# Attention of a vision block on 8 cores: masked head-by-slot context rows, a scatter ahead of the projection, and small VectorE operations on other engines

### What is the reference?

```python
def block2(hs):                          # hs = layernorm(h), per image 37 x 192
    normed = ln(hs, g1, b1)
    scores = sigmoid(normed @ Wr + br)
    idx = top_k(-scores, 6)              # attn_mask: the 6 lowest scores
    q, kk, v = heads(normed @ Wq + bq), heads(normed @ Wk + bk), heads(normed @ Wv + bv)  # 12 heads of 16
    ctx = softmax(q @ kk.T / 4) @ v
    attn_out = ctx @ Wo + bo
    w = scores / (scores.sum() + 1e-6)
    pooled = w @ normed
    mix_out = (normed + scores[:, None] * pooled) @ Wm + bm
    h = hs + where(attn_mask, attn_out, mix_out)
    n2 = ln(h, g2, b2)
    return h + gelu(n2 @ W1 + bf1) @ W2 + bf2
```

### What was edited?

Rows of the contexts are now (head, slot) pairs with the width on the free axis: the operands of the product of probabilities and values are swapped. VectorE masks them once with a constant (`own`), writing `ctx2`. One product with the transposed `sel`, repeated for every head, sums heads and scatters to tokens at once (`scatter`); ScalarE copies the result, and the projection yields token rows. The mixed rows are added in PSUM by a product with the identity, so VectorE takes the moments of layer norm 3 straight from PSUM, and ScalarE copies `h3`. The mix becomes two products (identity, and shared scores with the row of `bm`). The bias of keys, the copy of the mix's input and the laying out of `spread` move from VectorE to ScalarE, and `unrouted` to GpSimd; the gathered queries get bias and head mask in one operation for each half. The orders of all engines change accordingly.

```diff
--- before.py
+++ after.py
...
-        qk2, vm2 = spent(GT, G, 2 * E), sb("vm2", [MIXP, G, 2 * E])
+        qk2, m2 = spent(GT, G, 2 * E), sb("m2", [MIXP, G, E])
+        v2 = sb("v2", [GT, G, E])
         k2_t = sb("k2_t", [EH + 3, G, 2, GT])
-        q2 = sb("q2", [EH, G, 2, GS])
         q2_heads = sb("q2_heads", [EH + 3, G, 2, HS[0]])
         exp2, probs2 = spent(HS[0], G, 2 * GT), spent(HS[0], G, 2 * GT)
         negmax2, den2, den2_inv = (sb(n, [HS[0], G, 2]) for n in ("negmax2", "den2", "den2_inv"))
-        probs2_t, own = spent(GT, G, 2 * HS[0]), spent(EH, G, 2 * HS[0])
-        ctx2_t = sb("ctx2_t", [EH + 1, G, 2, WIDE])
-        attn2 = sb("attn2", [WIDE, G, E])
+        probs2_t = spent(GT, G, 2 * HS[0])
+        ctx2, ctx2_t = sb("ctx2", [HS[0], G, 2, EH + 1]), sb("ctx2_t", [EH + 1, G, 2, GT])
...
+            def keep_mask(g):
+                n = ROWS[g]
+                pool.wait_ge(less_done, g + 1)
+                pool.wait_ge(tied_done, g + 1)
+                pool.tensor_scalar(unrouted[0:n, g:g + 1], n_less[0:n, g:g + 1], n_tied[0:n, g:g + 1], float(SEL),
+                                   ALU.add, ALU.is_ge).then_inc(unrouted_ready, 1)
...
             normed(0)
             normed(1)
+            keep_mask(0)
             ln2(2)
+            keep_mask(1)
             softmax_2(0)
             softmax_2(1)
             merge(0)
             merge(1)
             ln3(0)
+            keep_mask(2)
...
+            def copy_m2(g):
+                n = ROWS[g]
+                act.wait_ge(vm2_done, g + 1)
+                act.wait_ge(v2_ready, g + 1)
+                if g == 0:
+                    act.wait_ge(m_padded, 1)
+                act.copy(m2[0:n, g], bank(VM_BANK, n, E, E)).then_inc(m2_ready, 1)
+
+            def bias_k2(g):
+                n = ROWS[g]
+                act.wait_ge(k2_turned, g + 1)
+                act.wait_ge(ld_vecs, 16)
+                for k in range(2):
+                    act.activation(k2_t[0:EH, g, k, 0:n], y_bank(g, EH, k * n, n), ACT.Identity, bias=bk[:, k:k + 1]).then_inc(k2t_ready, 1)
+
+            def lay_spread(g):
+                n = ROWS[g]
+                act.wait_ge(share_done, g + 1)
+                if g == 0:
+                    act.wait_ge(padded, PADS)
+                act.activation(spread[0:n, g, 0:n], mine[0:n, g, 0:n], ACT.Copy, scale=share[0:n, g:g + 1]).then_inc(spread_ready, 1)
+
+            def copy_h3(g):
+                n = ROWS[g]
+                act.wait_ge(stats3_done, g + 1)
+                act.copy(h3[0:n, g], y_bank(g, n, SCAT_AT, E)).then_inc(h3_copied, 1)
+
             def copy_selt(g):
                 n = ROWS[g]
-                act.wait_ge(q2_ready, g + 1)
-                act.copy(sel_t[:, g, 0:n], x_bank(g, WIDE, SELT_AT, n)).then_inc(selt_copied, 1)
+                act.wait_ge(q2h_ready, 2 * (g + 1))
+                act.copy(sel_t[0:HS[g], g, 0:n], x_bank(g, HS[g], SELT_AT, n)).then_inc(selt_copied, 1)
...
-            def copy_attn2(g):
-                act.wait_ge(ao_done, g + 1)
-                act.copy(attn2[:, g], x_bank(g, WIDE, AO_AT, E)).then_inc(attn2_copied, 1)
+            def copy_ctx2(g):
+                n = ROWS[g]
+                act.wait_ge(scat_done, g + 1)
+                act.copy(ctx2_t[:, g, :, 0:n], x_bank(g, EH + 1, 0, 2 * n).rearrange("p (k t) -> p k t", k=2)).then_inc(ctx2_copied, 1)
...
             round_n2(1)
             copy_ctx1(1, 2)
+            copy_m2(0)
             copy_qk2(1)
-            keep_unrouted(0)
+            bias_k2(0)
+            lay_spread(0)
             copy_selt(0)
             round_n2(2)
+            lay_spread(1)
+            keep_unrouted(0)
+            bias_k2(1)
             copy_selt(1)
             exp_score(2)
             exp_2(0)
+            copy_m2(1)
             exp_2(1)
             copy_qk2(2)
             keep_unrouted(1)
             copy_p2(0)
             copy_p2(1)
+            bias_k2(2)
+            copy_m2(2)
             copy_selt(2)
-            copy_attn2(0)
-            copy_attn2(1)
+            lay_spread(2)
+            copy_ctx2(0)
+            copy_ctx2(1)
             exp_2(2)
+            copy_h3(0)
+            copy_h3(1)
             copy_p2(2)
             round_n3(0)
             round_n3(1)
+            keep_unrouted(2)
             load_gelu()
-            copy_attn2(2)
+            copy_ctx2(2)
             gelu(0, 0)
-            keep_unrouted(2)
             gelu(0, 1)
             gelu(0, 2)
             gelu(0, 3)
             gelu(0, 4)
             gelu(0, 5)
+            copy_h3(2)
             round_n3(2)
...
-                    dve.wait_ge(padded, PADS)
-                dve.tensor_scalar(sel[0:n, g, 0:SLOTS[g]], cst("slot", n)[:, 0:SLOTS[g]], n_less[0:n, g:g + 1], n_tied[0:n, g:g + 1],
+                s = SLOTS[g]
+                dve.tensor_scalar(sel[0:n, g, 0:HC * s].rearrange("p (h s) -> p h s", h=HC), cst("slot", n)[:, 0:s].unsqueeze(1).broadcast_to([n, HC, s]), n_less[0:n, g:g + 1], n_tied[0:n, g:g + 1],
                                   ALU.subtract, ALU.is_equal).then_inc(sel_ready, 1)
-                dve.tensor_scalar(unrouted[0:n, g:g + 1], n_less[0:n, g:g + 1], n_tied[0:n, g:g + 1], float(SEL),
-                                  ALU.add, ALU.is_ge).then_inc(unrouted_ready, 1)
 
             def share_scores(g):
                 n = ROWS[g]
...
                 dve.reciprocal(total_inv[0:n, g:g + 1], total_e[0:n, g:g + 1]).then_inc(total_inv_done, 1)
                 dve.wait_ge(total_inv_done, g + 1)
                 dve.tensor_tensor(share[0:n, g:g + 1], score[0:n, g:g + 1], total_inv[0:n, g:g + 1], ALU.mult).then_inc(share_done, 1)
-                dve.wait_ge(share_done, g + 1)
-                dve.scalar_tensor_tensor(out=spread[0:n, g, 0:n], in0=mine[0:n, g, 0:n], scalar=share[0:n, g:g + 1], in1=ident[0:n, 0:n],
-                                         op0=ALU.mult, op1=ALU.add).then_inc(spread_ready, 1)
-
-            def copy_vm2(g):
+
+            def bias_v2(g):
                 n = ROWS[g]
                 dve.wait_ge(vm2_done, g + 1)
                 if g == 0:
                     dve.wait_ge(ld_more_rows, 16)
-                    dve.wait_ge(vm_padded, 1)
-                dve.tensor_tensor(vm2[0:n, g], bank(VM_BANK, n, 0, 2 * E), bv_none[0:n], ALU.add).then_inc(vm2_copied, 1)
-
-            def bias_k2(g):
-                n = ROWS[g]
-                dve.wait_ge(k2_turned, g + 1)
-                dve.tensor_tensor(k2_t[0:EH, g, :, 0:n], y_bank(g, EH, 0, 2 * n).rearrange("p (k t) -> p k t", k=2),
-                                  bk.unsqueeze(2).broadcast_to([EH, 2, n]), ALU.add).then_inc(k2t_ready, 1)
+                dve.tensor_tensor(v2[0:n, g], bank(VM_BANK, n, 0, E), bv[0:n], ALU.add).then_inc(v2_ready, 1)
+
 
             def q2_by_head(g):
                 s = SLOTS[g]
                 dve.wait_ge(gather_done, g + 1)
-                dve.tensor_tensor(q2[:, g, :, 0:s], x_bank(g, EH, GATHER_AT, 2 * s).rearrange("p (k s) -> p k s", k=2),
-                                  bq.unsqueeze(2).broadcast_to([EH, 2, s]), ALU.add).then_inc(q2_ready, 1)
-                dve.wait_ge(q2_ready, g + 1)
-                wide = [EH, 2, HC, s]
-                dve.tensor_tensor(q2_heads[0:EH, g, :, 0:HC * s].rearrange("p k (h s) -> p k h s", h=HC), q2[:, g, :, 0:s].unsqueeze(2).broadcast_to(wide),
-                                  cst("headq", EH).unsqueeze(1).unsqueeze(3).broadcast_to(wide), ALU.mult).then_inc(q2h_ready, 1)
+                wide = [EH, HC, s]
+                for k in range(2):
+                    dve.scalar_tensor_tensor(out=q2_heads[0:EH, g, k, 0:HC * s].rearrange("p (h s) -> p h s", h=HC),
+                                             in0=x_bank(g, EH, GATHER_AT + k * s, s).unsqueeze(1).broadcast_to(wide), scalar=bq[:, k:k + 1],
+                                             in1=cst("headq", EH).unsqueeze(2).broadcast_to(wide), op0=ALU.add, op1=ALU.mult).then_inc(q2h_ready, 1)
 
             def max_2(g):
                 n, s = ROWS[g], HS[g]
...
                 dve.wait_ge(exp2_ready, 2 * (g + 1))
                 dve.reciprocal(den2_inv[0:s, g], den2[0:s, g]).then_inc(den2_inv_ready, 1)
 
-            def own_ctx2(g):
-                s = SLOTS[g]
+            def mask_ctx2(g):
+                hs = HS[g]
                 dve.wait_ge(pv2_done, g + 1)
-                wide = [EH, 2, HC, s]
-                mine2 = own[:, g, 0:2 * HC * s].rearrange("p (k h s) -> p k h s", k=2, h=HC)
-                dve.tensor_tensor(mine2, y_bank(g, EH, 0, 2 * HC * s).rearrange("p (k h s) -> p k h s", k=2, h=HC),
-                                  cst("head", EH).unsqueeze(1).unsqueeze(3).broadcast_to(wide), ALU.mult).then_inc(own_done, 1)
-                dve.wait_ge(own_done, g + 1)
-                dve.tensor_reduce(ctx2_t[0:EH, g, :, 0:s], mine2.rearrange("p k h s -> p k s h"), AX_X, ALU.add).then_inc(ctx2_ready, 1)
-
-            def residual2(g):
-                n = ROWS[g]
```

(140 more changed lines are left out.)

28 lines of the change are left out of this document (9 added, 19 removed).

### What does the profiler show before the change?

One profiled execution on the slowest core, in us unless ns is written; L12 is line 12 of the kernel. 1 busy time (PEld: TensorE's weight loads), 2 busy tenths in 40 slices (PEclk: granted clock), 3 DMA queues, 4 the chain that ended last, 5 costly groups with the idle time before them and its releaser, 6 DMA issues.

```text
span 101.7 us, 1659 instructions; the slowest of 8 cores (98.3 to 101.7 us)
## 1 busy us (share of the span) xinstructions
PE 83.7 (82%) x539; PEld 73.8 (73%) x539; DVE 61.6 (61%) x183; ACT 40.6 (40%) x130; POOL 38.8 (38%) x63
## 2 busy tenths in 40 slices
PE   5955994699699958689997899599984589999980
PEld 5843983588598947588895888399862459999960
DVE  0002279933896795799878997895987970612110
ACT  0500056129544494976522230173424165533220
POOL 7300152306904908773953910202602981600000
PEclk9999999759999999999999999966999855799998
DMA  2989999202999990000000000000000000001100
GB/s 30 309 176 263 247 230 221 65 0 35 261 220 264 249 251 20 0 3 6 0 0 0 0 0 6 0 0 0 3 0 3 0 0 6 0 0 34 34 0 22
DMA packets 4284, 7.53 MB, mean 74 GB/s; under 512 B 1090, under 2 KB 2590, under 8 KB 4276
## 3 DMA queue, kind: packets, MB, share of 16 engines
q1 hardware_dynamic: 3748, 6.68, 27.3%
q10 hardware_dynamic: 528, 0.75, 3.1%
HBM read 7.20 MB, written 0.23 MB: 73 GB/s over the span
## 4 chain that ended last, share of the span: by engine, by line
PE 42%; DVE 23%; DMA 10%; POOL 8%; issue 7%; ACT 4%; SPq 2%; DVEq 0%; POOLq 0%
DMA w_v<-in_w_v 10%; PE pair L1341 6%; PE pair L1184 4%; POOL w_qk_lo L375 4%; PE pair L1172 3%; DVE w_v_hl L726 3%; DVE logits L764 2%; POOL bias L382 2%; DVE negmax L767 2%; DVE probs_t L779 2%; PE pair L1297 2%; DVE n L923 2%; PE pair L1323 2%; PE pair L1324 2%; PE pair L1282 2%
## 5 line engine op out<-in xcount | busy, mean ns | idle before, releaser
L554 ACT ACTIVATE logits<-logits,negmax 111x111 f32<-111x111 f32 (+1 forms) x24 | 8.7, 368 | 2.7 <-DVE negmax L767 2.7
L1060 PE MATMUL pair<-w_tok,x_t 128*111 128x192 f32 (+1 forms) x36 | 7.2, 349 | 2.6 <-DMA x_t<-in_x_t 2.5
L1184 PE MATMUL pair<-w_o,ctx_t 96*111 96x192 f32 (+1 forms) x48 | 8.7, 328 | 0.1
L1060 PEld LDWEIGHTS pair<-w_tok,x_t 128*111 128x111 f32 (+1 forms) x36 | 5.9, 179 | 3.7 <-DMA x_t<-in_x_t 2.0
L1184 PEld LDWEIGHTS pair<-w_o,ctx_t 96*111 96x111 f32 (+1 forms) x48 | 7.3, 165 | 0.6 <-ACT ctx_t L560 0.4
L390 POOL TENSOR_TENSOR probs<-logits,den_inv 111x444 f32<-111x444 f32 (+1 forms) x6 | 5.1, 844 | 6.8 <-DVE den_inv L772 6.8
L616 ACT ACTIVATE x_t<-pair,vecs 128x222 f32<-128x222 f32 (+1 forms) x12 | 4.6, 385 | 6.7 <-PE pair L1326 6.4
L705 DVE BATCH_NORM_STATS2 stats<-pair 111x6 f32<-111x192 f32 (+1 forms) x3 | 1.1, 361 | 9.6 <-PE pair L1064 9.6
L1341 PE MATMUL pair<-w_ff,x_t 128*111 128x192 f32 (+1 forms) x36 | 6.8, 331 | 0.0
L1172 PE MATMUL pair<-probs_t,v 111*96 111x111 f32 (+1 forms) x48 | 5.6, 258 | 1.3 <-DVE probs_t L779 1.3
L1172 PEld LDWEIGHTS pair<-probs_t,v 111*96 111x96 f32 (+1 forms) x48 | 4.9, 163 | 2.2 <-issue 1.2
(11 more groups left out here) (186 smaller groups left out, 263.6 us busy)
## 6 DMA issues: line engine op xcount, KB each, us to landing
w_qk<-in_w_qk SPq DMA_DIRECT2D x2, 384.0 KB, 8.8
w_tok<-in_w_tok ACTq DMA_DIRECT2D x2, 288.0 KB, 4.6
w_o<-in_w_o SPq DMA_DIRECT2D x1, 576.0 KB, 5.1
w_ff<-in_w_ff SPq DMA_DIRECT2D x1, 576.0 KB, 8.3
rows<-in_rows SPq DMA_DIRECT2D x1, 420.0 KB, 8.3
w_v<-in_w_v SPq DMA_DIRECT2D x2, 192.0 KB, 7.9
w_qk<-in_w_qk SPq DMA_DIRECT2D x2, 192.0 KB, 10.6
w_qk<-in_w_b SPq DMA_DIRECT2D x1, 384.0 KB, 4.8
```

The source lines that it names most:

```text
L554: act.activation(exp1[0:n, u, i * n:(i + 1) * n], logits[0:n, u, i * n:(i + 1) * n], ACT.Exp, bias=negmax[0:n, u, i:i + 1], accum_out=den1 ...
L1060: pe.matmul(out, x_of(g, c), w_tok[:, c], start=(c == 0), stop=False)
L1184: mm = pe.matmul(bank(WO_BANK, n, 0, E), ctx1_t[:, hd, cols(g)], w_o[:, hd], start=(hd == 0), stop=(hd == H1 - 1))
```

### What were the times without the change?

| what | value |
|---|---|
| time, median of 3 runs | 102.96 us (102.69 to 103.39) |
| the profiled execution, its span on the slowest core (core 4) | 101.7 us |
| spans of the 8 cores | 98.3 to 101.7 us |
| mean granted TensorE clock, core 4 | 0.930 |
| busy: PE / weight load / DVE / ACT / POOL | 83.7 / 73.8 / 61.6 / 40.6 / 38.8 us |
| the chain that ended last, by engine | PE 42%, DVE 23%, DMA 10%, POOL 8%, issue 7%, ACT 4% |

### Faster or slower?

New time over old: 1.043, so slower.

The change made the kernel slower: median 107.6 us (106.51 to 112.72, 5 runs) against 102.79 us for the kernel before (102.58 to 103.39, 5 runs on the same chip). The ratio is 1.043, 95% interval 1.031 to 1.056. The ratios in this text leave out runs in which one die was slowed or which took over 1.5% longer than the fastest of the same kernel, which left two of these five (106.86 and 107.6 us).

A forecast was written before the change was run, and what follows sets the result against it. It took a chain of waits, mostly through TensorE, as the bound: 1.2 + 0.4 + 0.5 and about 0.4 lost, less 0.6 and 0.8 gained, about +1.1 us. It predicted 104.1 us, between 101.8 and 105.6.

The forecast's parts named there:

- the wait behind the first mix copy: Second group's value product on TensorE waits for ScalarE's masked copy, now behind a rounding and a spread copy: 1.2 us later.
- the other waits in the front: Context copies behind the third group's ScalarE operations, 0.4 us lost; the other two mixes, about 0.4 us lost.
- shorter chains: Head reduction (0.53) and residual add (0.36) leave each group's chain; after extra copy width and longer projection, about 0.6 us gained.
- a lighter VectorE: Around 78 to 82 us, ahead of the first feed-forward product, less VectorE work gains 0.8 us.
- the tail: Around the first feed-forward product: scatter replaces the third group's projection ahead, a longer projection falls behind; net 0.5 us lost.
- The strongest other side: Added products keep TensorE's clock from halving from 82 to 87.5 us: 2.5 us back, about 101.4 us; faster by over 1%: 0.21.

The follow-up runs named there:

- the context part alone: Against the changed kernel, small operations returned to VectorE and the mix is one product; the rest of the change stays. 104.18 us, ratio to before 1.011.
- the kernel with one product of three left: Changed kernel with the h3 copy behind the first gelu and two of three products of the third group's projection left out; 106.37 us, ratio to before 1.031.

### Why was the prediction wrong?

The prediction was 104.1 us, in a range of 101.8 to 105.6, from a sum of +1.1 us; 107.6 us was measured, 4.3% (3.1 to 5.6) above before. The direction was right, the size was not.

**The main cause.** Most of the loss comes from handing small VectorE operations to ScalarE. With them, and the one that had gone to GpSimd, back on VectorE, the mix one product again and the new context rows kept, the kernel took 104.18 us, 1.1% (-0.4 to 2.6) above before instead of 4.3%, and a median core got back 2.5 of the 3.4 us that it had lost. The second product of the mixes is not what cost this: with it and the other identity products left out and ScalarE's copies kept, the kernel took 108.05 us. One consequence alone is over half of the 4.3%: ScalarE's masked copy of the first mix stood behind the rounding of a later transpose and the laying out of a spread, and TensorE idled 0.97 us ahead of the next group's value products, which wait for the PSUM bank that the copy empties. Moving that one copy up took the kernel from 107.6 to 104.89 us (2.0% above before); a median core gained 1.04 us by it. ScalarE works through its queue in order, so an added operation holds up everything behind it until its input has come. And VectorE's load was not what set the time: from the second group's score maximum to the first moments of layer norm 3 it was 89% busy before, 69% with the new context rows alone and 47% after the change, while this stage took 6.76, 6.76 and 7.68 us. The Trainium skill, page Perfetto Trace Analysis, section Optimizing Scalar/DVE Operations, says that offloading from VectorE to ScalarE may make sense when VectorE is saturated. At 89% busy in that stage VectorE looked near to it, and the runs show no gain even so: the chain of waits there ran through TensorE.

**Where the sum of +1.1 us and the measured loss part.** For a median core the waits in the front were put at 2.0 us and measured 2.0 (0.18 + 0.94 + 0.92 in the three stages up to the first moments of layer norm 3). The gains were put at 1.4 us and measured 0.43. The tail was put at 0.5 us and measured 1.8. That makes 3.4 us. The remaining 1.0 of the 4.4 us, an estimate from the ratio, is that the time is the slowest core's, for which the sum had nothing.

**Step: the wait behind the first mix copy, 1.2 us. Right as a wait.** 0.97 us was measured, and the stage between the first two score maxima grew by 0.94 us.

**Step missed: what that wait does to the clock.** On two of eight cores TensorE went to a granted clock of 0.50 (1.2 GHz) for 6.8 us in that region, where before two cores had 3.4 us and six none; these two cores needed 40.6 us for the second block from the third group's first residual on, five without such a stretch 38.5 to 39.4. With the copy moved up no core had more than 3.4 us. That the wait makes such cores likelier is borne out beyond the profiled executions: a mean clock below 0.92 was seen on 18 of 80 cores in the kernels that have the wait and on none of 168 in those that do not. The prediction looked at the clock only as a possible gain in the tail, and at one core; the time is that of the slowest of eight. The Trainium skill, page TensorE: Matmul & The Clock Gate, section HAM oscillation — how this bites in real kernels, describes TensorE falling back to the half rate where waits for DMA, far longer than this one, separate its bursts of work. The traces agree as to the direction alone: here a wait of 0.97 us was enough on some cores, and most cores with it kept the full clock.

**Step: the other waits in the front, 0.4 us for context copies and 0.4 for the other mixes. Right.** Between the second score maximum and the first moments the stage grew from 6.76 to 7.68 us, and it was 6.76 again with the small operations back on VectorE. Up to the first group's products of probabilities and values, behind the second mix, it grew by 0.40 us, and from there on, where the context copies stand, by 0.52. With the context copies moved ahead of the third group's copies on ScalarE, and two more places changed, the second part took 4.19 us, as the 4.18 of before; so that wait is one of order. The first part became 0.28 us longer in that run, as another of its moves put the copy of the second mix's input behind two exponentials. The 0.40 us is read in the trace as a longer hand-off: VectorE reads the values, ScalarE copies the mix's input after it, two products follow, and the copy of the probabilities stands behind the mix. That reading was not isolated by a run of its own; leaving out the second products gained 0.13 us there. Not in the sum was the second product of the first mix: the stage up to the first score maximum grew by 0.18 us, and took 0.33 us less than that with the identity products left out.

**Step failed: the gains of 0.6 us from shorter chains and 0.8 us from a lighter VectorE.** Of the 1.4 us only 0.43 came, in the stage between the first two moments, where the residual add is gone. With the context part alone the stage ahead of the first moments stayed at 6.76 us: TensorE came to the first group's contexts 4.4 us after the second maximum in both, busy with other products until then, so the reduction over heads was not on the path; and from there the scatter, its copy and three products took 2.3 us, as projection, copy, scatter and residual add had. From the second moments to the last normalised rows VectorE took 3.7 us before and after, so nothing came of its lighter load.

**Step failed: the tail, 0.5 us net.** Ahead of the feed-forward the prediction gained 1.06 us, 1.56 for the third group's projection less 0.5 for the scatter. The stage became 0.45 us shorter, because the first feed-forward product then waited for VectorE's low parts of the normalised rows, which ended 5.1 us after the second moments in both. Before, they were done at 83.21 us and the projection held up the product by another 0.56 us (core 4); after, they were done at 84.20 us and the product started 0.14 us later (core 3):

```profile
82.43 0.78 DVE L929 TENSOR_TENSOR n_lo<-pair,n_hi 128x222 fp32r<-128x222 f32 x2
...
83.77 0.64 PE L1322 MATMUL pair<-n_hi,w_qk_hi 128*128 128x222 f32 x1
```

```profile
83.81 0.39 DVE L961 TENSOR_TENSOR n_lo<-pair,n_hi 128x222 fp32r<-128x222 f32 x1 [0.35 <-ACT n_hi L644]
...
84.34 0.52 PE L1357 MATMUL pair<-n_hi,w_qk_hi 128*128 128x222 f32 x1
```

Behind it 1.5 us was expected to be lost, and 2.2 were, 2.1 of it with the context part alone too. The traces account for nearly all of it. ScalarE's copy of the third group's h3 stood behind all six gelus, and TensorE waited 0.61 us for the third group's rows; this was not in the sum at all, and moving the copy up was worth 0.89 us at equal half-clock time. Two more products in place of the scatter gave 0.43 us when left out besides, as a wait of 0.20 us appeared; the prediction had priced them at their half-clock length. And the half-clock time from the first feed-forward product on grew from 3.8 to 5.4 us at the median; at half the rate that is 0.8 us of work lost. The three make 2.1 us. The stretch itself was no longer than before, 6.8 us on six cores of eight before and on seven after and 10.2 on the others; but it began 3.8 us ahead of the first feed-forward product at the median before and 1.5 us ahead after, and so more of it fell on a stretch in which TensorE is full. The cores of a kernel differ much in this (2.4 to 5.6 us of it behind that product before, 4.0 to 6.9 after), and why it falls later stays open. The same page and section of the Trainium skill, TensorE: Matmul & The Clock Gate, reckons the penalty of throttled time as that time times one half; the 5.4 us from the first feed-forward product would cost 2.7 us by it and the 3.8 us of before 1.9, an estimate. The traces agree with that half: with it taken off, the way from the first feed-forward product to the last output is the same on the eight cores of a kernel within 0.08 us.

**The strongest other side** was that more products keep the clock up from 82 to 87.5 us. They did not: on every core of every kernel a stretch of at least 6.8 us at 0.50 lay around the first feed-forward product.

### What carries over to other kernels?

Before giving an operation to a less busy engine, look in that engine's in-order queue at what stands behind the new operation, and at when its input arrives; the idle share of the engine says nothing about it. Whether the first engine needs relief is read from the chain of waits in that stage, not from its busy share. Follow each move of an order by itself: of three made at once here, one took back half of what another had gained. A copy that frees a PSUM bank for TensorE belongs ahead of everything that waits for later work. Price a new idle gap of TensorE on all cores, not on one, and price work inside a half-clock stretch by its full-clock length.

### What did the runs show of the hardware?

The half-clock stretch in the front comes on some cores and not on others with the same program, and its length took two values, 3.4 and 6.8 us. Every core of every kernel had two idle gaps of TensorE ahead of it, of 0.57 and about 0.5 us. On the two cores that had a stretch of 3.4 us before the change, no idle time over 0.6 us lay in the 12 us ahead of it, so no longer one was needed. 6.8 us was seen only in kernels with the idle wait of 0.97 us (two cores after the change, and two in the kernel with one product of three left; none in the kernel with the h3 copy moved alone and in the one without identity products, which have the wait too; none in the kernel before, nor in the three kernels in which the wait was taken away). The four long stretches began 0.2 to 0.55 us into the wait; the six of 3.4 us in these kernels began 0.6 to 1.5 us after its start. Each kernel was looked at in one profiled execution, eight cores. The mean clocks of the other runs, 18 of 80 cores below 0.92 with the wait and none of 168 without, do not say where on a core the half-clock time lay.

Around the first feed-forward product all 64 profiled cores had a stretch at a granted clock of 0.50, of 6.8 or 10.2 us. How much of it fell behind that product set the difference between cores: with half of that time taken off, the eight cores of a kernel agree within 0.08 us.

Leaving out work can lengthen a stage: without the identity products two VectorE operations that then ran beside a GpSimd one took 0.69 and 1.16 us in place of 0.40 and 0.95, and the stage up to the first feed-forward product grew from 5.20 to 6.17 us. That the overlap is the reason was argued from the timelines, not isolated.
